# Attention B: whole-tile stores of the split queries and keys, first tiles normalised by VectorE, blocks without GpSimd's drain

## The diff under test

The two parts of a tile's queries and keys are stored by one transfer, in the order in which SBUF holds them; the DRAM tensor, the loads and the layouts of `k_T` and `q_apart` follow that order. In the prologue each of the first four tiles has one store with one semaphore, in place of stores by halves. The second tile's rows are loaded before the weights. VectorE normalises tiles 0 to 3 (GpSimd still takes the root), and GpSimd clears `q_apart`. TensorE projects tile 0 before it transposes tile 1. In attention A the last store of the split expert weights is issued before the last loads and the last rows. All blocks are opened with `no_gpsimd_drain=True`.

```diff
-        block = ctx.enter_context(nc.Block())
+        block = ctx.enter_context(nc.Block(no_gpsimd_drain=True))
...
+            store_split(TILES - 1, 1, TILES // 2 - 1)
-            store_split(TILES - 1, 1, TILES // 2 - 1)
...
-        k_T = sb("k_T", [P, 2, HEADS // 2, SEQ], F32R)
+        k_T = sb("k_T", [P, 2, 4, IB, KD, P], F32R)
...
-        first_stored = [[sem(f"first_stored{j}_{m}") for m in range(2)] for j in range(4)]
+        first_stored = [sem(f"first_stored{j}") for j in range(4)]
...
-        block = ctx.enter_context(nc.Block())
+        block = ctx.enter_context(nc.Block(no_gpsimd_drain=True))
...
         def place(h):
-            return h // 4 % 2 * 8 + h // 8 * 4 + h % 4
+            return h // 4 % 2 * 8 + h % 4 * KD + h // 8
         def own(j, k):
...
         def load_k(eng, j, k):
-            at = k % IB * P
-            if isinstance(j, int) and j < AHEAD:
-                eng.wait_ge(first_stored[j][1], 64)
+            if in_prologue(j):
+                eng.wait_ge(first_stored[j], 16)
-                wait_apart(eng, hl_stored[k % 2], 4 * own(j, k) - 128)
+                wait_apart(eng, hl_stored[k % 2], own(j, k) - 32)
-                rows = hl_d[k % BODY, half, KD:2 * KD, :, :, :, :].rearrange("c i d b t -> (d b) (c i) t")
+                rows = hl_d[k % BODY, half, :, :, :, KD:2 * KD, :].rearrange("i d b c t -> (d b) i (c t)")
-                    eng.dma_start(k_T[lo:lo + 32, k // IB % 2, :, at:at + P].bitcast(F32), rows)\
+                    eng.dma_start(k_T[lo:lo + 32, k // IB % 2, :, k % IB, :, :]
+                                  .rearrange("p i c t -> p i (c t)").bitcast(F32), rows)\
         def load_q(eng, j, k):
-            if isinstance(j, int) and j < AHEAD:
-                eng.wait_ge(first_stored[j][0], 64)
+            if in_prologue(j):
+                eng.wait_ge(first_stored[j], 16)
-                    rows = hl_d[k % BODY, half, 0:KD, :, :, a, :].rearrange("c i d t -> d (c i) t")
+                    rows = hl_d[k % BODY, half, :, :, a, 0:KD, :].rearrange("i d c t -> d i (c t)")
-                        eng.dma_start(q_apart[lo:lo + 32 - b:2, k % 2, half * 8:half * 8 + 8, :].bitcast(F32), rows)\
+                        eng.dma_start(q_apart[lo:lo + 32 - b:2, k % 2, half * 8:half * 8 + 8, :]
+                                      .rearrange("p (i c) t -> p i (c t)", c=KD).bitcast(F32), rows)\
         def load_tables(eng, h, rest):
...
-                for part in range(2):
-                    for half in range(2):
-                        sp.dma_start(hl_d[k % BODY, half, :, :, :, part, :].rearrange("n i d t -> (i d) n t"),
-                                     hl_T[half * 64:(half + 1) * 64, k % 4, part, :, :, :]
-                                     .rearrange("p m c t -> p (m c) t").bitcast(F32)).then_inc(hl_stored[k % 2], 16)
-            def store_first(j, m):
-                sp.wait_ge(hi_ready, j + 1)
-                sp.wait_ge(lo_ready, j + 1)
-                for part in range(2):
-                    for half in range(2):
-                        sp.dma_start(hl_d[j, half, m * KD:(m + 1) * KD, :, :, part, :]
-                                     .rearrange("n i d t -> (i d) n t"),
-                                     hl_T[half * 64:(half + 1) * 64, j, part, m, :, :].bitcast(F32))\
-                            .then_inc(first_stored[j][m], 16)
+                sp.dma_start(hl_d[k % BODY].rearrange("h i d b n t -> (h i d) (b n t)"),
+                             hl_T[:, k % 4, :, :, :, :].rearrange("p b m c t -> p (b m c t)").bitcast(F32))\
+                    .then_inc(first_stored[j] if in_prologue(j) else hl_stored[k % 2], 16)
             def load_xp(i, k):
...
+            load_x(1, 1)
-            load_x(1, 1)
-            store_first(0, 1)
-            store_first(0, 0)
+            store_parts(0, 0)
-            store_first(1, 1)
+            store_parts(1, 1)
-            store_first(2, 1)
-            store_first(3, 1)
+            load_x(6, 6)
+            store_parts(2, 2)
+            store_parts(3, 3)
-            load_x(6, 6)
-            for m in range(1, AHEAD):
-                store_first(m, 0)
...
-            def normalise(j, k):
+            def root(j, k):
...
+            def normalise(j, k):
+                p = k % 2
+                root(j, k)
...
-            normalise(0, 0)
-            normalise(1, 1)
+            root(0, 0)
+            root(1, 1)
+            root(2, 2)
-            for j in range(2, AHEAD + 2):
+            root(3, 3)
+            nc.gpsimd.memset(q_apart[:].rearrange("p b h t -> p (b h t)").bitcast(F32), 0.0).then_inc(q_cleared, 1)
+            pool.wait_ge(q_cleared, 1)
+            pool.wait_ge(xn_ready, AHEAD)
+            for j in range(AHEAD, AHEAD + 2):
             def split(j, k):
-                    for m in range(2):
-                        pool.wait_ge(first_stored[j - AHEAD][m], 64)
+                    pool.wait_ge(first_stored[j - AHEAD], 16)
-                    wait_apart(pool, hl_stored[k % 2], 4 * own(j, k) - 256)
+                    wait_apart(pool, hl_stored[k % 2], own(j, k) - 64)
...
+            def first_normal(j):
+                dve.wait_ge(pool_step, 2 * j + 2)
+                wait(dve, xt_ps, j - 1)
+                nc.vector.tensor_scalar(xn[:, j % 2, :], x_t[:, j % 2, :], mean_var[:, j % 2, 0:1],
+                                        rstd[:, j % 2:j % 2 + 1], ALU.subtract, ALU.mult).then_inc(xn_ready, 1)
+            first_normal(0)
+            first_normal(1)
...
-            nc.vector.memset(q_apart[:].rearrange("p b h t -> p (b h t)").bitcast(F32), 0.0).then_inc(q_cleared, 1)
+            first_normal(2)
...
+                if j == 0:
+                    first_normal(3)
             def step(i, k):
...
-                nc.tensor.matmul(S[(k * 16 + s) % 3][:], q_apart[:, k % 2, place(s), :],
-                                 k_T[:, k // IB % 2, place(s) % 8, :], start=True, stop=True).then_inc(s_done, 1)
+                nc.tensor.matmul(S[(k * 16 + s) % 3][:].rearrange("p (b t) -> p b t", b=IB),
+                                 q_apart[:, k % 2, place(s), :], k_T[:, k // IB % 2, s % 4, :, s // 8, :], start=True, stop=True).then_inc(s_done, 1)
             def transpose_e(i, s):
...
-            transpose_x(1, 1)
+                if j == 0:
+                    transpose_x(1, 1)
...
-        block = ctx.enter_context(nc.Block())
+        block = ctx.enter_context(nc.Block(no_gpsimd_drain=True))
         def xn_T(part, k, u):
...
-    hl_d = dram("queries_and_keys", (2 * SEQ // P, 2, 2 * KD, 4, 16, 2, P))
+    hl_d = dram("queries_and_keys", (2 * SEQ // P, 2, 4, 16, 2, 2 * KD, P))
```

## The program it belongs to

```python
def _L0_attn_b_ref(x, W_qkv, b_qkv, W_out, b_out, rel_bias):
    ...
    qkv = x @ W_qkv + b_qkv
    qkv = qkv.reshape(B, S, 3, NHEAD, D_K)
    q, k, v = (qkv[:, :, 0], qkv[:, :, 1], qkv[:, :, 2])
    scores = jnp.einsum('bihd,bjhd->bhij', q, k) / jnp.sqrt(jnp.float32(D_K))
    ...
    bias = rel_bias[rel]
    scores = scores + jnp.transpose(bias, (2, 0, 1))[None]
    attn = jax.nn.softmax(scores, axis=-1)
    out = jnp.einsum('bhij,bjhd->bihd', attn, v).reshape(B, S, D)
    return out @ W_out + b_out
...
x = x + _L0_attn_a_ref(_layernorm(x, axis=-1), ...)
x = x + _L0_ffn_ref(_layernorm(x, axis=-1), ...)
x = x + _L0_attn_b_ref(_layernorm(x, axis=-1), ...)
x = x + _L0_ffn_ref(_layernorm(x, axis=-1), ...)
```

## Where the time went without the edit

| what | us |
|---|---|
| time, median of 3 runs (lowest to highest) | 2301.72 (2301.2 to 2304.89) |
| the profiled execution's own time | 2312.32 |
| its span | 2310.6 |
| TensorE busy in it | 2171.5 (94%) |
| VectorE busy | 1613.0 (70%) |
| ScalarE busy | 1300.2 (56%) |
| GpSimd busy | 1104.0 (48%) |
| score products of attention B (L1339, 512 of them) | 246.2, mean 482 ns |
| time TensorE was idle just before those | 23.3, of it 19.8 put down to key loads |

### One profiled run, no edit

How to read it: one execution, slowest core, us unless ns; L and a number is a source line. 1 busy time by engine, 2 the same in 40 slices (tenths; PEclk the granted TensorE clock), 3 DMA queues, 4 the chain that set the end, 5 groups by cost and what they waited for, 6 DMA issues and landing times. The chain is left out here.

```text
span 2310.6 us, 62128 instructions
## 1 busy us (share of the span) xinstructions
PE 2171.5 (94%) x17346; PEld 1741.3 (75%) x17347; DVE 1613.0 (70%) x4230; ACT 1300.2 (56%) x2974; POOL 1104.0 (48%) x1440
## 2 busy tenths in 40 slices
PE   7999999969999999993999999999997999999997
PEld 4555555549998888872788888888876999888886
DVE  7999999946764544442888887888885685444443
ACT  5999999945233222321777777877884433322222
POOL 5888888642435556653222221222104163555564
PEclk9999999979999999996999999999997999999999
DMA  4777777743644454337533343333313355445433
GB/s 125 190 188 188 189 196 196 182 137 118 177 168 106 105 129 83 55 49 195 156 101 102 92 104 97 101 100 100 80 33 115 114 178 170 105 106 131 82 53 43
DMA packets 305705, 285.14 MB, mean 123 GB/s; under 512 B 33042, under 2 KB 269842, under 8 KB 303442
## 3 DMA queue, kind: packets, MB, share of 16 engines
q1 hardware_dynamic: 268498, 221.75, 34.9%
q0 software_dynamic: 27264, 37.46, 10.1%
q10 hardware_dynamic: 9760, 23.60, 2.9%
HBM read 166.99 MB, written 99.18 MB: 115 GB/s over the span
## 5 line engine op out<-in xcount | busy, mean ns | idle before, releaser
L2444 PE MATMUL f_bank<-f_ring,f_late_r 128*128 x1704 | 458.1, 404 | 3.8 <-issue 3.7
L1213 DVE CUSTOM_DVE_ANT_0 ab_e_t<-ab_s,ab_toep 128x512 f32<-128x512 f32 x512 | 348.2, 685 | 80.1 <-PE ab_s L1339 70.4
L435 ACT ACTIVATE aa_e_t<-aa_s,aa_neg_max 128x512 f32<-128x512 f32 x512 | 349.9, 709 | 32.9 <-DVE aa_neg_max L512 32.5
L1118 ACT ACTIVATE ab_e_t<-ab_e_t,ab_neg_max 128x512 f32<-128x512 f32 x512 | 346.9, 718 | 13.1 <-DVE ab_neg_max L1213 13.1
L512 DVE TENSOR_REDUCE aa_neg_max<-aa_s 128x1 f32<-128x512 f32 x512 | 333.3, 678 | 21.0 <-PE aa_s L640 19.0
L2444 PEld LDWEIGHTS f_bank<-f_ring,f_late_r 128*128 128x128 f32 x1704 | 300.2, 188 | 60.7 <-issue 8.0
L1347 PE MATMUL ab_et<-ab_ident_r,ab_e_t 128*128 128x128 f32 x2048 | 316.1, 277 | 4.7 <-ACT ab_e_t L1118 2.8
L1980 ACT ACTIVATE f_gate<-f_bank 128x512 f32<-128x512 f32 x142 | 84.9, 598 | 355.9 <-PE f_bank L2444 355.9
L2265 DVE TENSOR_TENSOR f_hid_T_low<-f_bank,f_hid_T_high 128x512 fp32r<-128x512 f32 x142 | 98.2, 691 | 263.7 <-ACT f_hid_T_high L1991 263.7
L1347 PEld LDWEIGHTS ab_et<-ab_ident_r,ab_e_t 128*128 128x128 f32 x2048 | 237.6, 141 | 59.2 <-issue 27.1
L1339 PE MATMUL ab_s<-ab_k_T,ab_q_apart 128*128 128x512 f32 x512 | 246.2, 482 | 23.3 <-DMA ab_k_T<-queries_and_keys 19.8
(11 more groups left out here) (248 smaller groups left out, 4413.4 us busy)
## 6 DMA issues: line engine op xcount, KB each, us to landing
aa_k_T<-aa_qk_T SPq DMA_DIRECT2D x128, 128.0 KB, 2.5
experts_up<-aa_w_split SPq DMA_DIRECT2D x32, 512.0 KB, 3.5
f_ring<-experts_up SPq DMA_DIRECT2D x32, 512.0 KB, 5.5
ab_q_apart<-queries_and_keys SPq DMA_DIRECT2D x248, 64.0 KB, 2.3
ab_k_T<-queries_and_keys SPq DMA_DIRECT2D x120, 128.0 KB, 2.9
queries_and_keys<-ab_hl_T SPq DMA_DIRECT2D x112, 128.0 KB, 2.5
f_ring<-experts_up ACTq DMA_DIRECT2D x6, 2048.0 KB, 8.2
token_rows<-f_xn_all SPq DMA_DIRECT2D x16, 518.0 KB, 9.0
```

The lines of the kernel that those rows point to most:

```text
L435: nc.scalar.activation(e_t[:, g, e, :], S[e][:], ACT.Exp, bias=shift, scale=-1.0, accum_out=den[:, g, e:e + 1]).then_inc(exp_done, 1)
L1118: nc.scalar.activation(e_t[:, q, :], e_t[:, q, :], ACT.Exp, bias=neg_max[:, q:q + 1], scale=-1.0)\
L1213: nc.vector.tensor_tensor_reduce(out=e_t[:, s % 8, :], in0=S[(k * 16 + s) % 3][:], in1=toep[:, s, at:at + SEQ], scale=1.0, scalar=3.0e38, ...
L2444: last = nc.tensor.matmul(bank[:], x_T_parts[x_part][:, p, k, :], ring[:, slot, up_weights(k, w_part, col)], start=x_part + w_part + k == ...
```

## On the chip

Run time went down by 0.62%.

| what | before | after |
|---|---|---|
| median, us (lowest to highest, 5 runs each) | 2301.72 (2299.66 to 2304.89) | 2286.62 (2285.29 to 2292.06) |
| ratio of the times, 95% interval | | 0.9938 [0.9923, 0.9953] |
| span of the profiled execution, us | 2310.6 | 2284.9 |
| score products of attention B, mean ns | 482 | 483 |
| DMA packets in the launch | 305705 | 242471 |

The kernel is 14.3 us faster by the ratio (0.62% of 2301.72; the interval is 10.8 to 17.7 us), 15.1 us by the medians. The two spans differ by more, 25.7 us: the profiled execution of before was 10.6 us above its median, and the FFNs' middles, which the change doesn't touch, took 550.6 to 557.8 us from a block's start to its last scatter in the six executions profiled for this study.

The account below looks back on a forecast made before the run. TensorE, the busiest engine, waits for keys at attention B's opening; TensorE and VectorE set the body. Savings of 10 + 2 + 4 = 16 us from 2301.7 give about 2286 us, 2278 to 2294 in 8 cases of 10.

Parts of the forecast that it names:

- A's end: End of attention A: with the last split store sent earlier, the next block starts about 2 us sooner.
- the opening of attention B: Start of attention B, before its first score product: fewer stores and a shorter tile chain save 10 us.
- the FFN ends: From the last scatter to the block's end: 2 us of drain on each of two FFN ends, 4 us saved.
- the keys land as soon as their chain of tiles allows: Attention B's opening: last split near 1073 us, store landed near 1077, keys issued by 1079 and landed by 1084.
- The body stays as it is: The body, set by TensorE and VectorE, should stay as it is; no saving was forecast there.
- The way to a slower kernel: Attention B's 512 score products: 50 ns more each returns 25.6 us, giving about 2311 us; slower had chance 0.04.

## Afterwards

### Why the prediction's sum was right and two of its terms were not

The main cause of the gain is the drain of GpSimd at the end of the two FFN blocks. With it a block's end came 8.5 us after the start of the last scatter, the transfer by which GpSimd adds the last rows to the output; without it 4.1: 4.4 us at each, 8.8 in all. Taking only the drain off made the kernel 9.2 us faster (ratio 0.9960 [0.9945, 0.9975]), and putting only the drain back left 6.9 us of the gain of 14.3 (ratio 0.9970 [0.9957, 0.9983]). The rest is attention B, shorter by 5.3 us, and attention A's end, shorter by 2.6 us; by the trace the three make 16.7 us, measured were 14.3 by the ratio, with an interval of 10.8 to 17.7. Which of the edits to attention B carries its 5.3 us was not separated by a run.

- The total was right: 2286 us forecast, 2286.62 measured. It was right by luck, because errors cancelled: of its three terms the opening of attention B gave 7.4 us less than forecast and the FFN ends 4.8 us more, and the rest of attention B, put at nothing, gave 2.7 us.
- A's end was right: earlier split stores were to save 2 us and saved 2.6, with the drain on as well as off (3.15 and 3.23 us left of 5.82).
- The FFN ends were under-sized. The reading was that 4.7 us pass between the landing of the last scatter and the end, 0.6 of which is needed; only 2 us of the 4.1 between them were put down to the drain. All of it was: 4.4 us at each. The rows had the price, and the discount on it had no row behind it.
- The opening of attention B was over-sized, 10 us forecast and 2.6 measured. The step that failed is that the keys land as soon as their chain of tiles allows: the fourth tile's queries and keys split into their parts at about 23 us after the block's start, its keys issued by 29, landed by 34. Measured: 24.7, 33.7, 41.6. So 1.7 us were lost up to the split, 3.0 from there to the last issue and 2.9 in the landing. The last key load sat on ScalarE's queue behind eight query loads, whose issue took 5.62 us; the kernel before had them there too, for 5.41 us. And its data landed 7.9 us after the last issue (8.8 before), since SyncE sent bias tables, weights and the second tile's queries into the same DMA engines. With those held back until the keys had landed, it was 3.4 us, and the first score started at 36.5 us instead of 41.6, with the split in the same place, which shows the contention. What the later split cost stays open: with GpSimd's clearing of the query tile moved away from VectorE's normalising, the split came 0.9 us sooner, but the query loads then waited 1.6 us for that clearing, and the first score came at 42.3 us.
- "The body stays as it is" was wrong in the kernel's favour by 2.7 us, and all of it lies in the first tile: from the first score product to the end of that tile's last addition it took 66.7 us before and 63.9 after. The tables that crowd the keys are needed soon after them: VectorE waited 4.0 us for bias tables before and not at all after. With SyncE's further transfers held until the keys had landed, the wait was back at 4.6 us and the first tile at 68.8, and attention B took 691.5 us in all, against 691.9. What holding these transfers back gained for the keys was lost on the tables.
- The way to a slower kernel, score products made longer by keys in four separated pieces, did not come about: 483 ns each, 482 before.

The opening alone is not repeatable to better than 2.4 us: with the drain back, and nothing changed in attention B, it took 44.0 us, so its 2.6 us are no larger than the spread. The gain of attention B shows when the first tile is counted in. From the block's start to the end of the first tile's last addition it took 110.9 us before and 110.8 with only the drain off; with the new attention B it took 105.4, 107.9 with the drain back, 106.2 with the clearing moved and 105.4 with SyncE held. The block as a whole took 697.2 and 697.1 us with the old attention B, 691.5 to 693.2 with the new one.

### What to carry to other kernels

Look at what lies between the last piece of work and the next block's first instruction, compare it with a block end of the same kernel that has no such piece, and count the whole difference. Before shortening the issue of transfers, look at the DMA share of the stretch. Here it was near 1 before the change already (0.99 to 1.05), and the queue that was set free sent its next transfers into the same engines, beside what was waited for. Look, too, at what the awaited transfer's own queue issues ahead of it. Then ask for which of them something waits, first and last, and add up both waits; a gain in one alone may only move it.

### What the runs showed that was not expected

VectorE's normalising of a tile (TENSOR_SCALAR, 128x256 f32 in SBUF) took 0.41 us with no memset beside it, 3.57 us beside a GpSimd memset that began 0.08 us earlier and took 3.51 us, and 1.86 us beside one that began 0.08 us earlier and took 1.80 us. Both times it ended about 0.14 us after the memset, so its length followed the memset's. With the memset elsewhere it took 0.41 us again. There VectorE's subtraction of two operands (TENSOR_TENSOR, 128x512, at 1066.09) ran beside the moved memset (1065.54 to 1069.06) in its usual 0.69 us. The changed kernel's other case, from its timeline:

```profile
1046.58 1.80 POOL L1043 MEMSET ab_v_t<- 128x2048 f32 x1
1046.66 1.86 DVE L1240 TENSOR_SCALAR ab_xn<-ab_x_t,ab_mean_var,ab_rstd 128x256 f32<-128x256 f32 x1 [1.00 <-POOL ab_rstd L1025]
```

The Trainium skill, "SBUF — State Buffer", section "Who interferes with whom", says that VectorE and GpSimd share a pair of ports, that some VectorE operations, tensor_scalar among them, can take it in their two-port modes, and that whoever issues first holds it for the whole instruction while the other is blocked. The traces agree, with the 3.57 and 0.41 us above.

The drain behind scatters issued by GpSimd cost 4.4 us at each FFN end although the block had already waited for their landing; at the ends of attention A and B, where GpSimd issues none, it cost nothing that shows: from the last addition to the next block 3.15 us with it and 3.23 without it at A's end, 3.18 and 3.58 with it and 3.52 to 3.70 without it at B's.

The last keys were loaded by ScalarE's queue and delayed by SyncE's transfers: 7.9 us from last issue to landing, 3.4 with those held. The Trainium skill, "DMA: Bandwidth & Descriptors", section "Issuing engines are not separate DMA queues", says that transfers run on the same 16 engines and interleave whichever engine started them. These two numbers agree with it.
